# Two-layer graph attention on 8 cores: the order of scores and outputs on TensorE in the first layer

**Profile.** The page is one execution under the profiler, slowest core; times in us unless marked ns, Lnnn a source line. Parts: engine busy times, 40 slices in busy tenths (PEclk is TensorE's granted clock), DMA queues, the critical chain, the costliest instruction groups (busy, mean ns, idle before and its releaser), DMA issues.

```text
span 489.4 us, 12391 instructions; the slowest of 8 cores (484.9 to 489.4 us)
## 1 busy us (share of the span) xinstructions
PE 439.8 (90%) x5236; PEld 318.8 (65%) x5253; DVE 401.2 (82%) x712; ACT 317.3 (65%) x405; POOL 350.1 (72%) x299
## 2 busy tenths in 40 slices
PE   3997999999999989999989999889679999899992
PEld 2563766767776756777666767577336776676782
DVE  2436889999989998999899999988899799784634
ACT  2334868877657859658777647455347867969870
POOL 1223878889798899999899798888836455564661
PEclk9999999999999999999999999999999999999998
DMA  7893900751001023102111010001100000100102
GB/s 199 102 155 62 173 2 1 131 68 22 1 3 44 3 44 86 25 3 66 25 23 46 1 45 3 1 1 44 46 0 0 2 1 2 43 1 1 44 1 86
DMA packets 17238, 19.66 MB, mean 40 GB/s; under 512 B 1312, under 2 KB 15648, under 8 KB 17184
## 3 DMA queue, kind: packets, MB, share of 16 engines
q0 software_dynamic: 7488, 8.39, 11.5%
q1 hardware_dynamic: 9696, 10.49, 8.5%
HBM read 23.07 MB, written 2.10 MB: 51 GB/s over the span
## 4 chain that ended last, share of the span: by engine, by line
PE 40%; DVE 27%; POOL 9%; ACT 9%; DMA 8%; issue 5%; SPq 1%; POOLq 0%; ACTq 0%; DVEq 0%
PE S L1341 9%; PE R L1372 9%; DVE probs L871 9%; DMA limit<-adj 6%; POOL prest L477 5%; DVE R L1055 3%; PE S L1495 3%; PE R L1295 3%; PE S L1496 3%; PE S L1497 3%; PE R L1368 3%; ACT probs L642 3%; DVE st L907 2%; DMA x1t<-x 2%; DVE probs L1152 2%
## 5 line engine op out<-in xcount | busy, mean ns | idle before, releaser
L477 POOL TENSOR_TENSOR prest<-probs 128x1024 f16<-128x1024 f32 x96 | 182.6, 1917 | 31.6 <-ACT probs L642 31.3
L642 ACT ACTIVATE probs<-probs,lift 128x1024 f32<-128x1024 f32 x128 | 145.5, 1148 | 80.1 <-DVE probs L871 79.8
L871 DVE SCALAR_TENSOR_TENSOR probs<-S,limit 128x1024 f32<-128x1024 f32 x128 | 151.3, 1215 | 2.1 <-PE S L1341 1.8
L1368 PE MATMUL R<-V,probs 128*128 128x65 f16 x768 | 100.7, 194 | 4.1 <-DVE osb L898 1.6
L1341 PE MATMUL S<-Q,K 64*128 64x512 f16 x768 | 96.2, 378 | 8.9 <-DVE probs L871 8.8
L1368 PEld LDWEIGHTS R<-V,probs 128*128 128x128 bf16 x768 | 83.6, 113 | 29.9 <-issue 18.2
L1369 PE MATMUL R<-V,probs 128*128 128x64 f16 x768 | 100.6, 194 | 0.0
L1370 PE MATMUL R<-V,prest 128*128 128x65 f16 x768 | 99.4, 192 | 0.0
L1372 PE MATMUL R<-V,probs 128*128 128x65 f32 x512 | 89.7, 288 | 0.0
L1372 PEld LDWEIGHTS R<-V,probs 128*128 128x128 f32 x512 | 76.7, 190 | 0.0
L1370 PEld LDWEIGHTS R<-V,prest 128*128 128x128 f16 x768 | 72.4, 99 | 0.0
(11 more groups left out here) (177 smaller groups left out, 769.9 us busy)
## 6 DMA issues: line engine op xcount, KB each, us to landing
limit<-adj POOLq DMA_DIRECT2D x12, 512.0 KB, 8.9
xin<-x SPq DMA_DIRECT2D x5, 512.0 KB, 4.0
Q<-x1t SPq DMA_DIRECT2D x4, 512.0 KB, 2.9
out<-x1t SPq DMA_DIRECT2D x3, 512.0 KB, 2.9
probs<-x SPq DMA_DIRECT2D x2, 512.0 KB, 15.3
Q<-adj POOLq DMA_DIRECT2D x4, 256.0 KB, 3.9
x1t<-x SPq DMA_DIRECT2D x1, 512.0 KB, 11.7
WTh<-adj POOLq DMA_DIRECT2D x2, 256.0 KB, 3.8
```

Of the source, the lines that this page charges most:

```text
L477: pool.tensor_tensor(prest[:, t % SLOTS, :, :], probs[:, t % SLOTS, :, :], pbf[:, t % SLOTS, :, :], ALU.subtract).then_inc(pool_rest_made, 1)
L642: act.activation(probs[:, t % SLOTS, :, :], probs[:, t % SLOTS, :, :], ACT.Exp, scale=1.0 / SC, bias=lift[:, 0:1]).then_inc(exped, 1)
L871: dve.scalar_tensor_tensor(probs[:, t % SLOTS, :, :], S[:, t % 2, :, :], -CLIP, limit[:, tile(t), blk(n)].unsqueeze(1).to_broadcast([P, 2, ...
L1368: pe.matmul(o, lhsT=hi, rhs=Vp[:, m, 0, h, :], start=i == 0, stop=False)
```

**Timings so far.**

| | before |
|---|---|
| time, median of 3 runs | 489.76 us (489.66 to 490.42) |
| profiled execution | 491.23 us, span of its slowest core 489.4 us |
| busy, share of the span | PE 90%, DVE 82%, POOL 72%, ACT 65% |
| `score` matmuls (S, L1341) | 96.2 us busy, 768 of them, mean 378 ns |
| `clip` (L871) | 151.3 us busy, 128 of them, mean 1215 ns |
| `prest` (L477) | 182.6 us busy, 96 of them, mean 1917 ns |
| chain that ended last | PE 40%, DVE 27%, POOL 9%, ACT 9%, DMA 8% |

**Reference program.**

```python
# layer 0, B=8 N=2048 F=256, 4 heads of 64, key chunks of 256
q, k, v = x @ Wq.T + bq, x @ Wk.T + bk, x @ Wv.T + bv
scores = clip(einsum('bhnd,bhjcd->bhnjc', q, kc) / 8, -10, 10)
scores = where(mask == 0, -10, scores)
ctx    = einsum('bhnjc,bhjcd->bhnd', softmax(scores, -1), vc)   # softmax in each chunk, summed over chunks
x      = layernorm(x + layernorm_affine(ctx @ Wo.T + bo + x))
# layer 1
h      = x @ W
e      = leaky_relu(s1[:, :, None] + s2[:, None, :]) + (1 - adj) * -1e9
x      = layernorm(x + softmax(e, -1) @ h)
```

**Modification.** In the first layer, the outputs of the first head are issued between the two scores of a pair instead of behind both. The very first pair with outputs (p == LAG) keeps its order. No other engine's program changes.

```diff
                     score(n, 2 * u, no_wait=p == 0)
                     if first and u == 0:
                         pe.wait_ge(k_split, NB + AHEAD)
+                    if p > LAG:
+                        pv(2 * (p - LAG))
                     score(n, 2 * u + 1, no_wait=p == 0)
...
                         pe.wait_ge(v_ones, 2)
+                    if p == LAG:
+                        pv(2 * (p - LAG))
                     if p >= LAG:
-                        pv(2 * (p - LAG))
                         pv(2 * (p - LAG) + 1)
```

**Effect.** Run time went up by 1.8%.

The changed kernel takes 497.95 us (median of 4 runs) against 489.76 us for the kernel before in the same comparison: the ratio is 1.018, with a 95% interval of 1.0163 to 1.0196. The kernel is slower, in the direction of the forecast and at the far end of its range, with a loss almost three times as large as the 3 us expected. The profiled execution took 497.33 us, with a span of 495.5 us.

The account below looks back on a forecast made before the run. The prediction took TensorE and VectorE as both almost full in the first layer. Turns cost 4.8 us, hidden waits return about 2 us, net about 3 us more: 492.8 us, range 487.5 to 498.5.

Parts of the forecast that it names:

- the direction of the forecast: Whole kernel: slower, chance 0.59; within 0.2%, 0.13; faster by over 0.2%, 0.28.
- the 3 us expected: Whole kernel: net loss of about 3 us, from 4.8 us for turns against about 2 us of hidden waits.
- splitting a pair's twelve score matmuls: TensorE, first layer: turning from scores to outputs and back twice a pair costs an estimated 0.23 us more a pair.
- 0.82 us for six scores: TensorE: two separate sixes cost 1.64 us where twelve scores together take 1.40, 0.24 more.
- an overlap of this part with the outputs' 0.11: TensorE, each pair: the 0.24 us for split scores and 0.11 for the first output may overlap, giving 0.23.
- the net of turns and hidden waits: First layer: turns cost 4.8 us, hidden waits give back about 2 us, so about 3 us more.
- the 21 pairs whose twelve scores stood whole on the chain of waits: First layer, 80 to 320 us: only these pairs pay for the turn, 4.8 us in all.
- 2 us for waits that the outputs would fill: Scores wait for the clip 19 times, 14.2 us; filling these with first-head outputs gains about 2 us.
- The price of the late second score: First layer: the second score, behind outputs waiting for GpSimd's rests, can cost a little where GpSimd is behind.
- The strongest case for a gain: Turns almost free under weight loads, VectorE's 6.5 us of output waits removed: about 485 us; faster by over 0.2%, chance 0.28.

**Why the prediction had the direction right and the size wrong.**

- **The main cause is TensorE's extra turns between scores and outputs.** The prediction said that splitting a pair's twelve score matmuls costs 0.23 us where TensorE is the limit. The trace after shows 0.22: six scores take 0.75 us each time where twelve took 1.40, and each first output matmul behind scores takes 0.14 us where the next takes 0.03. A kernel with only a quarter of the first head's outputs between the two scores, in blocks 1 to 3, paid the same 0.22 us a pair, though VectorE waited no longer for scores than before (1.9 against 1.8 us), and the layer grew by 3.7 us. The profile prints the scores' weights as 64 x 128 and the outputs' as 128 x 128. The Trainium skill, "TensorEngine Tiling (Array Packing)", Key Properties, says that changing the tiling mode drains TensorE; the 0.22 us agrees with that, though no run here changed the shape alone.
- **That the size of one turn came out was in part luck.** The prediction took 0.82 us for six scores from a run that began behind a wait of 0.31 us; in a full stretch it is 0.75, so the scores' part is 0.10 us and not 0.24. It then took off a third for an overlap of this part with the outputs' 0.11, and the two parts simply add. The two errors cancel.
- **The step that failed most: how many pairs pay for the turn, and so the net of turns and hidden waits.** The prediction charged the turn to the 21 pairs whose twelve scores stood whole on the chain of waits, 4.8 us, and took off 2 us for waits that the outputs would fill: about 3 us. In the trace after, 39 of 63 pairs are 0.20 to 0.25 us longer, 8.4 us together, and eleven, in which TensorE had waited before, are shorter by 3.4 together. So the turns were charged to too few pairs, and the waits that went gave back more than the 2 us credited. With the old order in one pair of block 0 alone, which takes out the collision told in the next point, the layer still grew by 5.5 us, where the prediction had 3. That 17 of its 21 pairs lie in blocks 1 to 3, and 17 x 0.22 gives the 3.7 us of the kernel with a quarter between, is chance: 30 pairs of these blocks paid there, and others gave back.
- **A VectorE operation outside the loop was not in the sum.** The prediction looked at scores, clips and outputs only. In block 0 the operation that places the output bias now begins just behind the start of a GpSimd operation and takes 1.82 us in place of 0.28. With the old order in that one pair alone, it took 0.28 us again, the layer 278.7 us in place of 280.6, and the kernel 496.84 us: 1.9 us of the layer's loss are this collision with the turn of that one pair (0.2). The operation for the low part of the second layer's weights was caught in the same way (1.72 us in place of 0.69), but TensorE, busy for 28.00 of the 28 us around it, did not wait for it, so it is not a term of the loss as far as the trace shows. The Trainium skill, "SBUF — State Buffer", Who interferes with whom, says that VectorE and GpSimd share a pair of ports, held for a whole instruction by whichever comes first, for VectorE operations in a two-port mode or, against a GpSimd operation that reads SBUF, with two inputs in SBUF. The trace agrees: the bias operation took 0.28 us when it began 0.22 us ahead of GpSimd and 1.82 when it began 0.16 us behind.
- **The price of the late second score was put too low.** The waits of scores for the clip did go, from 14.2 to 2.7 us between 80 and 310 us, but the second score then stood behind the first head's outputs, and VectorE's wait for scores rose from 1.6 to 8.1. The prediction put this at "a little", where GpSimd is behind; TensorE's outputs waited for a rest once, 0.5 us. Lateness costs 1.3 us in blocks 1 to 3: with block 0 as before, the layer took 278.2 us with the whole of the first head's outputs between the scores and 276.9 with a quarter.
- **The strongest case for a gain, about 485 us, did not come.** It needed turns that cost almost nothing. VectorE's own waits for outputs did fall, from 6.5 to 2.1 us, and the layer grew all the same.
- **The sum as measured:** the first layer grows by 7.4 us, 3.0 in block 0 and 4.3 in blocks 1 to 3; 1.9 of it are the collision of the bias operation with the turn of its pair, and the other 5.5 the net of the turns, the lateness and the waits that went. In blocks 1 to 3 alone, with block 0 as before, the new order costs 5.0, of which 3.7 stay when only a quarter of the outputs stands between the scores. The whole kernel's ratio of 1.018 is 8.8 us (8.2 by the medians). Three cores of the profiled execution lost another 1.0 to 2.3 us in the layer at a lowered clock, but its slowest core is none of them: its layer took 280.6 us, and what comes behind the layer 165.7 in place of the 164.4 to 165.0 of the other cores, with two stretches of it at a clock of 0.50. The slowest core before had 165.6 there, with one such stretch. How the rest of the 8.8 us comes about was not shown.

**What to carry to other kernels.**

On a saturated TensorE, count how often it turns between two kinds of matmuls (here of different weight shapes; that the shape is the reason was not shown): with equal work, one more turn there and back a pair cost 0.22 us, and almost every pair in which TensorE did not wait paid it, not only those on the chain that ended last. Filling a wait with work pays less if the stream behind it is what the next engine needs. When a change shifts one engine by a few tenths of a microsecond, look for its rare operations that run against GpSimd, for a shift of 0.4 us made one of them 1.5 us longer here. Compare the start of each loop step in two traces first: the steps in the lag tell separate causes apart. Do it on the engine that is the limit, for a step on another engine can vanish again: one of 1.07 us on VectorE never reached TensorE.

**What the runs showed of the hardware that was not expected.**

The wait of 1.9 us behind the bias operation lowered the granted TensorE clock on some cores and not on others. The busy times of core 3 of the changed kernel (us; busy us and count of TensorE, its weight loads, VectorE, ScalarE and GpSimd; granted clock; DMA share, GB/s):

```profile
66.00:68.00 2.00, 0.81 (x9) 0.82 (x9) 1.97 (x3) 0.00 (x0) 0.00 (x0) 0.78 0.00 0
68.00:72.00 4.00, 4.00 (x36) 2.77 (x34) 3.24 (x6) 3.28 (x3) 1.96 (x1) 0.50 0.00 0
72.00:74.00 2.00, 2.00 (x21) 0.88 (x18) 0.61 (x1) 1.15 (x1) 0.13 (x1) 0.51 0.00 0
74.00:78.00 4.00, 4.00 (x65) 2.99 (x64) 3.76 (x6) 2.15 (x2) 3.11 (x2) 1.00 0.02 4
```

TensorE was busy for 0.81 of 2 us, and then ran at 0.50, the 1.2 GHz level, until 74 us; this core's layer took 282.9 us. Core 0 went through the same wait with a clock of 1.00 throughout, and its layer took 280.6. With the old order in the pair of the collision alone, which takes the collision out, all eight cores took 278.7. So one collision of 1.5 us on VectorE can cost a core 4 us: 1.9 directly and 2.3 by the clock.

The kernel with the first head's outputs ahead of both scores in blocks 1 to 3 showed it again. Behind a wait of 1.8 us of TensorE for probabilities, its clock went to 0.50 for a few us on seven cores, whose layer took 279.1 to 279.2 us, and stayed at 1.00 on one, whose layer took 278.1. Core 0, one of the seven, and then the core that stayed up, core 2:

```profile
178.00:180.00 2.00, 2.00 (x12) 0.79 (x13) 1.44 (x7) 0.14 (x1) 2.00 (x2) 0.50 0.49 85
178.00:180.00 2.00, 2.00 (x23) 1.03 (x20) 1.97 (x7) 0.46 (x1) 2.00 (x2) 1.00 0.14 25
```
